# Rounding two pairs' low-rank parts together in the first step of an attention and expert layer

## The chip, the cores and the metric

One core of a Trainium2 chip runs the whole kernel in one launch. The metric is the device time of that launch in microseconds, lower is better. A kernel's time is the median of several runs.

## The reference, cut to what matters

The layer embeds 16 sequences of 128 tokens, adds a low-rank (LoRA) embedding of rank 16, runs gated linear attention with 4 heads, and then 8 experts, each of which sees its own 16 positions of each sequence:

```python
h  = base_weight.T[x] + lora_A[x] @ lora_B          # lookup of 272 floats per token
n  = layernorm(h)
q, k, v, g = n @ Wq, n @ Wk, n @ Wv, n @ Wg         # 256, 256, 512, 512 columns
gk = log_sigmoid(n @ gk_w1 @ gk_w2 + gk_b2) / 16    # gk_w1: 256 x 16, gk_w2: 16 x 256
b  = cumsum(gk, within chunks of 64)
o  = linear_attention(q * exp(b) * scale, k * exp(-b), v, causal)
h  = h + (rms_norm_per_head(o) * g_norm * silu(g)) @ Wo
h  = h + experts(layernorm(h))                      # silu(x @ w1) * (x @ w3) @ w2, 8 experts
```

All of it is float32. The kernel multiplies at that precision by splitting each operand into a rounded part and a remainder (`hi` of type float32r, `lo` = value minus `hi`), and by adding three products: hi by hi, lo by hi, hi by lo.

## The kernel before, in words

Every engine runs its own list of instructions, ordered by hand; semaphores tie the lists together. The 16 sequences are worked on in 8 pairs of 256 tokens. The attention part is a software pipeline of steps: in step `i` the pair `i+1` (`en`) is embedded, pair `i` (`fw`) goes through its projections, pair `i-1` (`bk`) through scores and values, and pair `i-2` (`cc`) through the output projection. Steps 0 to 2 and the last are written out, the others are a loop. Ahead of step 0 an opening embeds and normalizes pair 0. Behind the steps come the eight experts.

What bears on step 0:

- **Gathers.** POOL issues indirect DMAs: two for pair 0 into `open_G`, then two for pair 1 into `G` (`gather(1)`, L463), and in each step two more for the next pair (L405 to L416). `gather(2)` is issued in step 0 behind pair 1's layer-norm scale (`veps` L448, `rstd` L451).
- **The low-rank path of a pair.** TensorE transposes the 16 LoRA columns of `G` into `lr_ps[:, 0]` (`rank_transposes`, L1202) and projects the normalized tokens onto gk_w1's 16 columns into `lr_ps[:, 1]` (L1213). ScalarE rounds (copies) them into `lr_x` and copies the rounded part to a second block of rows (L580 to L582, L591 to L593); VectorE writes the remainder into a third (L872, L883). One matmul then makes the LoRA product (`lora`, L1185) or the gate's pre-activation `z` (`gates`, L1129), from which ScalarE (Abs, Exp, Ln, L543 to L547) and VectorE (L793) make `gk`.
- **Two roundings in step 0.** Pair 0's rank projection has its own semaphores (`opening["rank"]`, ...) and is rounded by itself; then, behind `log_sigmoid(0)`, pair 1's transposes are rounded in a second round. In every later step one copy takes both (`rank_parts`).
- **TensorE's list in step 0** is: rank projection, q and k, `gates(0)`, `rank_transposes`, `v_proj(0, 0)`, `lora` of pair 1, `output_gate(0, 0)`, the cumulative sum (`cum`, L1253), `v_proj(0, 1)`, `output_gate(0, 1)`; step 1 then begins with the transposes of pair 1's normalized tokens (L1175), scores, rank transposes and rank projection.
- **Bank 7** of the accumulator holds both `lora_ps` and `g_ps[0]`. So `output_gate(0, 0)` waits until VectorE has read the LoRA product into `Hres` (L892, semaphore `h_done`).
- **The projection weights** arrive in three DMAs and are rounded on ScalarE in three parts. VectorE makes the remainders of the first two (L722); the remainder of the gate's 512 columns is made on POOL (L467, `wa_g_lo_done`).
- **SP's list** issues the loads in the order attention weights, w_o (L312, which waits for both gathers of pair 1), expert 0 (L325 to L331), then, when all attention weights have their remainders (`wo_lo`, L941, is the last), expert 1.

Of the kernel before, what the change touches and what calls it, by code (L numbers as in the profile page):

```python
# [18 lines left out]
VOCAB, RANK = 8000, 16  # L19
# [6 lines left out]
KT = D // P  # L26
# [38 lines left out]
def layer_kernel(nc, ids, table, w_attn, w_o, low_rank, g_norm, w13, w2,  # L65
# [5 lines left out]
    with ctx:  # L71
# [74 lines left out]
        def lr_in_bank(b):  # L146
# [21 lines left out]
        wa_hi_done, wa_lo_done, ones_done = sem("wa_hi_done"), sem("wa_lo_done"), sem("ones_done")  # L168
        wa_g_lo_done = sem("wa_g_lo_done")
        lr_hi_done, lr_lo_done = sem("lr_hi_done"), sem("lr_lo_done")  # L170
# [31 lines left out]
        opening = {name: sem(f"opening_{name}") for name in  # L202
                   ("lrx", "lrx_hi", "lrx_dup", "lrx_lo", "lora", "h", "bn", "mv", "log", "rstd", "xn", "xt", "xhi",
                    "rank", "rank_hi", "rank_dup", "rank_lo")}
        closing = {name: sem(f"closing_{name}") for name in
# [44 lines left out]
        def rank_parts(i):  # L250

            parts = [p for p in range(2) if on(i + 1 - p) and not opened(i + 1 - p)]
            return slice(parts[0], parts[-1] + 1) if parts else None
# [41 lines left out]
        def _(sp):  # L295
# [38 lines left out]

            sp.wait_ge(wa_lo_done, 3)
            sp.wait_ge(wa_g_lo_done, 1)
            load_expert(1, 1)
# [44 lines left out]
        def _(pool):  # L382
# [58 lines left out]
            def step(i):  # L441
# [18 lines left out]
                if first_chunk(i):  # L460
# [3 lines left out]

            wa_raw = raw[1][:, 0:KT * WCOLS].rearrange("p (k n) -> p k n", k=KT)
            pool.wait_ge(wa_hi_done, 3)
            nc.gpsimd.tensor_tensor(wa_lo[:, :, WQK:WQKG], wa_raw[:, :, WQK:WQKG],  # L467
                                    wa_hi[:, :, WQK:WQKG].bitcast(f32), ALU.subtract).then_inc(wa_g_lo_done, 1)
            for i in range(3):
# [30 lines left out]
        def _(act):  # L500
# [68 lines left out]
            def step(i):  # L569
# [6 lines left out]
                if isinstance(i, int) and i == 0:  # L576
                    act.wait_ge(wa_v_in, 16)
                    copy(wa_hi[:, :, WQKG:], wa_raw[:, :, WQKG:]).then_inc(wa_hi_done, 1)
                    act.wait_ge(opening["rank"], 1)
                    copy(lr_x[0:RANK, 1, :], lr_ps[:, 1, :]).then_inc(opening["rank_hi"], 1)  # L580
                    act.wait_ge(opening["rank_hi"], 1)
                    copy(lr_x[2 * BLK:2 * BLK + RANK, 1, :], lr_x[0:RANK, 1, :].bitcast(f32)).then_inc(opening["rank_dup"], 1)  # L582
                    act.wait_ge(wa_g_in, 16)
                    copy(wa_hi[:, :, WQK:WQKG], wa_raw[:, :, WQK:WQKG]).then_inc(wa_hi_done, 1)
                    log_sigmoid(0)
                parts = rank_parts(i)
                if parts:
                    act.wait_ge(lrx_done, i + 2)
                    need(act, lora_done, least(i + 1, NP))
                    need(act, z_done, i)  # L590
                    copy(lr_x[0:RANK, parts, :], lr_ps[:, parts, :]).then_inc(lrx_hi_done, 1)  # L591
                    act.wait_ge(lrx_hi_done, i + 2)
                    copy(lr_x[2 * BLK:2 * BLK + RANK, parts, :], lr_x[0:RANK, parts, :].bitcast(f32)).then_inc(lrx_dup_done, 1)  # L593
                if first_chunk(i):
                    c = i - 2
                    act.wait_ge(raw13a_in[0], 16)
                    act.wait_ge(raw13b_in[0], 16)
                    act.wait_ge(raw2_in[0], 16)
                    copy(e_hi[:, first13(c)], raw[0][:, first13(c)]).then_inc(w13_hi_done, 1)
                    cols = first2(c)  # L600
                    copy(e_hi[:, cols], raw[0][:, cols]).then_inc(w2_hi_done, 1)
# [7 lines left out]
                if on(cc):  # L609
                    x2_high(cc)  # L610
                if on(fw) and not late(fw) and not opened(fw):
                    log_sigmoid(fw)
# [85 lines left out]
        def _(dve):  # L698
# [163 lines left out]
            def step(i):  # L862
# [6 lines left out]
                if isinstance(i, int) and i == 0:  # L869
                    wa_low(2, slice(WQKG, WCOLS))  # L870
                    dve.wait_ge(opening["rank_hi"], 1)
                    nc.vector.tensor_tensor(lr_x[BLK:BLK + RANK, 1, :], lr_ps[:, 1, :],  # L872
                                            lr_x[0:RANK, 1, :].bitcast(f32), ALU.subtract).then_inc(opening["rank_lo"], 1)
                    log_sigmoid(0)
                if on(bk):
# [5 lines left out]
                if parts:  # L881
                    dve.wait_ge(lrx_hi_done, i + 2)
                    nc.vector.tensor_tensor(lr_x[BLK:BLK + RANK, parts, :], lr_ps[:, parts, :],  # L883
                                            lr_x[0:RANK, parts, :].bitcast(f32), ALU.subtract).then_inc(lrx_lo_done, 1)
                if on(cc):
                    second_normed(cc)
# [23 lines left out]
                else:  # L910
                    if not opened(fw):
                        log_sigmoid(fw)
                    if on(bk):
# [114 lines left out]
        def _(pe):  # L1028
# [28 lines left out]
            def output_projection(j, t, wo_ps=wo_ps):  # L1057
                if isinstance(j, int) and j == 0:
                    pe.wait_ge(wa_lo_done, 3)

# [31 lines left out]
            def output_gate(j, t):  # L1092
                if isinstance(j, int) and j == 0:
                    pe.wait_ge(wa_g_lo_done, 1)
                if late(j):
# [24 lines left out]
            def gates(j):  # L1120
                if opened(j):
                    pe.wait_ge(opening["rank_dup"], 1)
                    pe.wait_ge(opening["rank_lo"], 1)
                else:
                    pe.wait_ge(lrx_dup_done, j + 2)
                    pe.wait_ge(lrx_lo_done, j + 2)
                need(pe, am_done, 2 * j - 1)
# [39 lines left out]
            def step(i):  # L1167
# [25 lines left out]
                if on(cc):  # L1193
                    output_projection(cc, 1).then_inc(wo_done, 1)
                def rank_transposes():
                    j = en
# [6 lines left out]
                    return last  # L1203

                if on(en) and not opened(fw):
                    rank_transposes()
                if on(fw):
                    j = fw
                    pe.wait_ge(xlo_done, j + 1)
                    if isinstance(j, int) and j == 0:  # L1210
                        pe.wait_ge(wa_lo_done, 1)
                    need(pe, silu_done, 2 * j)
                    split_mm(lr_ps[:, 1, :], weights(0, RANK), tokens(0, PT)).then_inc(  # L1213
                        opening["rank"] if opened(j) else lrx_done, 1)
                    need(pe, qg_done, j)
# [6 lines left out]
                    last.then_inc(k_done, 1)  # L1222
                if opened(fw):
                    gates(fw)
                    rank_transposes().then_inc(lrx_done, 1)
                elif on(en):
                    lora()
# [5 lines left out]
                if on(cc):  # L1233
                    xt2(cc)
                if on(fw) and not late(fw) and not opened(fw):
                    gates(fw)
                if on(fw):
                    j = fw
                    if not on(bk):
                        v_proj(fw, 0)  # L1240
                        lora()
                    if not late(fw):
                        output_gate(j, 0)
# [151 lines left out]
```

## Time and profile before

| | |
|---|---|
| median of 3 runs | 281.72 us (281.59 to 282.27) |
| the profiled execution | 282.63 us, of which the span of the trace is 279.8 us |
| TensorE matmul busy (PE) | 266.5 us, 95% of the span |
| VectorE busy (DVE) | 217.1 us, 78% |
| ScalarE busy (ACT) | 180.2 us, 64% |
| GpSimd busy (POOL) | 116.4 us, 42% |
| mean granted TensorE clock | 0.993 of full |

Times within the trace count from the start of the span. PEld is TensorE's loading of stationary operands, SP the engine that issues most DMAs. A matmul row's duration contains the pipeline's depth, so matmuls that follow each other start closer together than they are long; their pitch is read from start to start.

### The profile page before, as it was taken

Reading aid. Unit: us, or ns where it says so; the run is one execution under the profiler, and the core shown is the slowest. Engines: PE = TensorE matmul, PEld = TensorE weight load, DVE = VectorE, ACT = ScalarE, POOL = GpSimd, SP = SyncE. Lnnn points to the kernel's source line nnn. Section 1 sums busy time; section 2 is a strip of 40 time slices with the busy share of each in tenths; the row PEclk is TensorE's granted clock in tenths of the full one; section 3 lists DMA queues with packets and bytes.
Section 4 is the critical chain, followed back from the end, with each engine's and each line's share of the span. In section 5 each row is a group of like instructions: output and inputs, shape, how many; then the busy total and the mean of one; then the engine's idle time right before and its main releaser. Section 6 shows DMA issues by size and latency. Waiting matters only on the chain.

```text
span 279.8 us, 6207 instructions
## 1 busy us (share of the span) xinstructions
PE 266.5 (95%) x2012; PEld 242.6 (87%) x2012; DVE 217.1 (78%) x455; ACT 180.2 (64%) x360; POOL 116.4 (42%) x144
## 2 busy tenths in 40 slices
PE   6687999999999999999999899999999999999994
PEld 6566798988979889889899789999999999999993
DVE  3634857787797878887975877598999999899852
ACT  4472767575874884767759542477777777777631
POOL 5333134145253461351602233365566566566400
PEclk9997999999999999999999999999999999999999
DMA  4673552102103011021000002933849476550210
GB/s 125 176 272 159 137 225 33 46 2 41 40 1 62 15 25 52 0 40 37 0 10 30 0 6 86 378 117 106 287 153 312 178 246 190 203 189 0 75 39 37
DMA packets 11490, 28.89 MB, mean 103 GB/s; under 512 B 1392, under 2 KB 6000, under 8 KB 11472
## 3 DMA queue, kind: packets, MB, share of 16 engines
q1 hardware_dynamic: 10704, 26.44, 27.4%
q0 software_dynamic: 768, 2.23, 4.6%
q8 instruction: 9, 0.15, 0.2%
q14 instruction: 9, 0.07, 0.1%
HBM read 24.47 MB, written 4.19 MB: 102 GB/s over the span
## 4 chain that ended last, share of the span: by engine, by line
PE 82%; issue 7%; DVE 5%; ACT 3%; POOL 1%; DMA 1%; DVEq 0%; POOLq 0%
PE bank L1035 19%; PE bank L1037 17%; PE bank L1036 17%; PE bank L1326 5%; PE bank L1325 5%; PE bank L1088 4%; PE bank L1328 3%; PE bank L1141 3%; PE bank L1117 3%; PE bank L1253 2%; DMA og<-table,ids_ok 1%; PE bank L1175 1%; PE bank L1076 1%; DVE og L775 1%; ACT x_hi L502 1%
## 5 line engine op out<-in xcount | busy, mean ns | idle before, releaser
L491 POOL TENSOR_TENSOR e_lo<-raw,e_hi 128x512 fp32r<-128x512 f32 (+1 forms) x42 | 54.1, 1293 | 35.6 <-ACT e_hi L502 35.4
L1035 PE MATMUL bank<-x_hi,e_hi 128*128 (+1 forms) x176 | 49.9, 283 | 0.4 <-DVE x_lo L976 0.4
L1037 PE MATMUL bank<-x_hi,e_lo 128*128 (+1 forms) x176 | 48.9, 278 | 0.0
L1036 PE MATMUL bank<-x_lo,e_hi 128*128 (+1 forms) x176 | 48.9, 278 | 0.0
L502 ACT ACTIVATE e_hi<-raw 128x512 fp32r<-128x512 f32 (+2 forms) x96 | 46.9, 495 | 0.1
L1013 DVE TENSOR_TENSOR o_lo<-og,o_hi 128x256 fp32r<-128x256 f32 x40 | 33.8, 845 | 5.6 <-ACT o_hi L502 4.6
L1035 PEld LDWEIGHTS bank<-x_hi,e_hi 128*128 128x128 f32 x176 | 33.1, 188 | 1.5 <-DVE x_lo L976 0.6
L1036 PEld LDWEIGHTS bank<-x_lo,e_hi 128*128 128x128 f32 x176 | 33.1, 188 | 0.0
L1037 PEld LDWEIGHTS bank<-x_hi,e_lo 128*128 128x128 f32 x176 | 33.1, 188 | 0.0
L502 ACT ACTIVATE o_hi<-og 128x256 fp32r<-128x256 f32 (+1 forms) x48 | 20.1, 419 | 19.0 <-DVE og L1005 18.8
L984 DVE TENSOR_TENSOR e_lo<-raw,e_hi 128x256 fp32r<-128x256 f32 (+1 forms) x42 | 29.5, 703 | 0.0
L1326 PE MATMUL bank<-e_lo,o_hi 128*128 128x256 f32 (+1 forms) x96 | 28.5, 297 | 0.0
L1325 PE MATMUL bank<-e_hi,o_hi 128*128 128x256 f32 x96 | 28.0, 291 | 0.4 <-DVE o_hi L1013 0.4
L1035 PE MATMUL bank<-wa_hi,x_hi 128*128 128x512 f32 x64 | 27.2, 425 | 0.9 <-DVE Hres L892 0.9
L1037 PE MATMUL bank<-wa_hi,x_lo 128*128 128x512 f32 x64 | 25.8, 404 | 0.0
L1036 PE MATMUL bank<-wa_lo,x_hi 128*128 128x512 f32 x64 | 25.7, 402 | 0.0
L678 ACT ACTIVATE am<-bank 128x256 f32<-128x256 f32 (+1 forms) x48 | 18.0, 375 | 11.8 <-PE bank L1037 11.6
L1005 DVE TENSOR_TENSOR og<-am,bank 128x256 f32<-128x256 f32 (+1 forms) x48 | 19.9, 415 | 7.2 <-ACT am L678 6.4
L1035 PE MATMUL bank<-x_hi,wa_hi 128*128 128x256 f32 (+1 forms) x80 | 22.8, 285 | 0.4 <-DVE x_lo L858 0.3
L1037 PE MATMUL bank<-x_hi,wa_lo 128*128 128x256 f32 (+1 forms) x80 | 22.6, 283 | 0.0
L1036 PE MATMUL bank<-x_lo,wa_hi 128*128 128x256 f32 (+1 forms) x80 | 22.4, 280 | 0.0
L1328 PE MATMUL bank<-e_hi,o_lo 128*128 128x256 f32 x80 | 22.3, 279 | 0.0
(122 smaller groups left out, 688.4 us busy)
## 6 DMA issues: line engine op xcount, KB each, us to landing
raw<-w SPq DMA_DIRECT2D x16, 768.0 KB, 5.1
raw<-w SPq DMA_DIRECT2D x8, 640.0 KB, 5.3
scratch<-Hres SPq DMA_DIRECT2D x8, 256.0 KB, 2.1
sg<-scratch SPq DMA_DIRECT2D x8, 256.0 KB, 3.9
out<-v_sb SPq DMA_DIRECT2D x8, 256.0 KB, 2.7
raw<-w_attn SPq DMA_DIRECT2D x2, 512.0 KB, 5.4
raw<-w_attn SPq DMA_DIRECT2D x1, 528.0 KB, 3.8
raw<-w_o SPq DMA_DIRECT2D x1, 512.0 KB, 4.0
```

Source lines behind the costliest of these rows:

```text
L491: nc.gpsimd.tensor_tensor(e_lo[:, a:a + n], raw[1 - s][:, a:a + n], e_hi[:, a:a + n].bitcast(f32), ALU.subtract).then_inc(w13_lo_done, 1)
L502: return nc.scalar.activation(dst, src, ACT.Copy)
L678: nc.scalar.activation(s_act[0:r, w:w + ET], gu_ps[c % 3][0:r, 0:ET], ACT.Silu).then_inc(act_done, 1)
L984: nc.vector.tensor_tensor(e_lo[0:r, a:a + n], raw[1 - s][0:r, a:a + n], e_hi[0:r, a:a + n].bitcast(f32), ALU.subtract).then_inc(w2_lo_done, 1)
L1005: nc.vector.tensor_tensor(h32[0:r, w:w + ET], s_act[0:r, w:w + ET], up, ALU.mult).then_inc(mul_done, 1)
L1013: nc.vector.tensor_tensor(low, h32[0:r, w:w + ET], h_hi[0:r, w:w + ET].bitcast(f32), ALU.subtract).then_inc(hlo_done, 1)
L1035: mm(out, wh, xh, start=k == 0, stop=False)
L1036: mm(out, wh, xl, start=False, stop=False)
L1037: last = mm(out, wl, xh, start=False, stop=k == n - 1)
L1325: mm(y, h_hi[:, h], e_hi[:, a:a + D], start=c == 0, stop=False)
L1326: last = mm(y, h_hi[0:r, h], e_lo[0:r, a:a + D], start=False, stop=c == FC - 1)
L1328: last = mm(y, h_lo[:, h], e_hi[:, a:a + D], start=False, stop=False)
```

## The change

Pair 1's rank transposes move from behind `gates(0)` to directly behind pair 0's rank projection, ahead of q and k, and one semaphore stands for both. ScalarE and VectorE round both parts in one round (16 x 512 instead of 16 x 256 twice). `lora` of pair 1 goes ahead of `gates(0)` and `v_proj(0, 0)`. `log_sigmoid(0)` takes the place that it has in the other steps: on VectorE behind pair 1's `Hres` and its statistics, on ScalarE behind the gate's weight copy. The gate's weight remainder moves from POOL to VectorE, between the low-rank remainder and `Hres`.

```diff
@@ SP
-            sp.wait_ge(wa_lo_done, 3)
-            sp.wait_ge(wa_g_lo_done, 1)
+            sp.wait_ge(wa_lo_done, 4)
             load_expert(1, 1)
@@ rank_parts
-            parts = [p for p in range(2) if on(i + 1 - p) and not opened(i + 1 - p)]
+            parts = [p for p in range(2) if on(i + 1 - p)]
@@ POOL
             gather(1)
-            pool.wait_ge(wa_hi_done, 3)
-            nc.gpsimd.tensor_tensor(wa_lo[:, :, WQK:WQKG], wa_raw[:, :, WQK:WQKG],
-                                    wa_hi[:, :, WQK:WQKG].bitcast(f32), ALU.subtract).then_inc(wa_g_lo_done, 1)
@@ ACT step
                     act.wait_ge(wa_v_in, 16)
                     copy(wa_hi[:, :, WQKG:], wa_raw[:, :, WQKG:]).then_inc(wa_hi_done, 1)
-                    act.wait_ge(opening["rank"], 1)
-                    copy(lr_x[0:RANK, 1, :], lr_ps[:, 1, :]).then_inc(opening["rank_hi"], 1)
-                    act.wait_ge(opening["rank_hi"], 1)
-                    copy(lr_x[2 * BLK:2 * BLK + RANK, 1, :], lr_x[0:RANK, 1, :].bitcast(f32)).then_inc(opening["rank_dup"], 1)
-                    act.wait_ge(wa_g_in, 16)
-                    copy(wa_hi[:, :, WQK:WQKG], wa_raw[:, :, WQK:WQKG]).then_inc(wa_hi_done, 1)
-                    log_sigmoid(0)
                 parts = rank_parts(i)
                 if parts:
                     act.wait_ge(lrx_done, i + 2)
                     ...
                     copy(lr_x[2 * BLK:2 * BLK + RANK, parts, :], lr_x[0:RANK, parts, :].bitcast(f32)).then_inc(lrx_dup_done, 1)
+                if isinstance(i, int) and i == 0:
+                    act.wait_ge(wa_g_in, 16)
+                    copy(wa_hi[:, :, WQK:WQKG], wa_raw[:, :, WQK:WQKG]).then_inc(wa_hi_done, 1)
@@
-                if on(fw) and not late(fw) and not opened(fw):
+                if on(fw) and not late(fw):
                     log_sigmoid(fw)
@@ DVE step
                     wa_low(2, slice(WQKG, WCOLS))
-                    dve.wait_ge(opening["rank_hi"], 1)
-                    nc.vector.tensor_tensor(lr_x[BLK:BLK + RANK, 1, :], lr_ps[:, 1, :],
-                                            lr_x[0:RANK, 1, :].bitcast(f32), ALU.subtract).then_inc(opening["rank_lo"], 1)
-                    log_sigmoid(0)
@@
                     nc.vector.tensor_tensor(lr_x[BLK:BLK + RANK, parts, :], lr_ps[:, parts, :],
                                             lr_x[0:RANK, parts, :].bitcast(f32), ALU.subtract).then_inc(lrx_lo_done, 1)
+                if isinstance(i, int) and i == 0:
+                    wa_low(3, slice(WQK, WQKG))
@@
-                    if not opened(fw):
-                        log_sigmoid(fw)
+                    log_sigmoid(fw)
@@ PE, output_gate (output_projection waits for wa_lo_done 4 instead of 3)
                 if isinstance(j, int) and j == 0:
-                    pe.wait_ge(wa_g_lo_done, 1)
+                    pe.wait_ge(wa_lo_done, 3)
@@ PE, gates
-                if opened(j):
-                    pe.wait_ge(opening["rank_dup"], 1)
-                    pe.wait_ge(opening["rank_lo"], 1)
-                else:
-                    pe.wait_ge(lrx_dup_done, j + 2)
-                    pe.wait_ge(lrx_lo_done, j + 2)
+                pe.wait_ge(lrx_dup_done, j + 2)
+                pe.wait_ge(lrx_lo_done, j + 2)
@@ PE step (rank_transposes is renamed rank_of_next)
-                    split_mm(lr_ps[:, 1, :], weights(0, RANK), tokens(0, PT)).then_inc(
-                        opening["rank"] if opened(j) else lrx_done, 1)
+                    last = split_mm(lr_ps[:, 1, :], weights(0, RANK), tokens(0, PT))
+                    if opened(fw):
+                        last = rank_of_next()
+                    last.then_inc(lrx_done, 1)
@@
-                if opened(fw):
-                    gates(fw)
-                    rank_transposes().then_inc(lrx_done, 1)
-                elif on(en):
+                if on(en):
                     lora()
@@
-                if on(fw) and not late(fw) and not opened(fw):
+                if on(fw) and not late(fw):
                     gates(fw)
                 if on(fw):
                     j = fw
                     if not on(bk):
                         v_proj(fw, 0)
-                        lora()
```

## Rows read from the trace of the kernel before

**Rows 1.** Windows from 20.1 to 25.7: busy us (instructions) by engine, granted clock, DMA share, GB/s

```profile
20.10:21.70 1.60, 0.01 (x1) 0.05 (x1) 1.10 (x2) 1.54 (x4) 0.00 (x0) 1.00 0.99 407
21.70:23.00 1.30, 0.45 (x2) 0.26 (x3) 0.69 (x1) 0.00 (x0) 0.00 (x0) 1.00 1.06 434
23.00:25.70 2.70, 2.67 (x7) 2.12 (x8) 1.18 (x5) 0.00 (x0) 1.08 (x3) 0.52 0.25 99
```

**Rows 2.** Timeline of TensorE: start, us, engine, line, out<-in, [idle before <-releaser]

```profile
14.44 0.29 PE L1035 MATMUL bank<-x_hi,wa_hi 128*16 128x256 f32 x1 [0.26 <-DVE x_lo L858]
18.00 0.40 PE L1129 MATMUL bank<-lr_w,lr_x 81*128 81x256 f32 x2
18.38 0.48 PE L1035 MATMUL bank<-wa_hi,x_hi 128*128 128x512 f32 x1
21.68 0.47 PE L1185 MATMUL bank<-lr_w,lr_x 81*128 81x256 f32 x2 [1.65 <-DVE lr_x L883]
23.02 0.69 PE L1035 MATMUL bank<-wa_hi,x_hi 128*128 128x512 f32 x1 [0.87 <-DVE Hres L892]
25.65 1.48 PE L1253 MATMUL bank<-cum_w,gk 128*128 128x128 f32 x8
26.88 0.47 PE L1035 MATMUL bank<-wa_hi,x_hi 128*128 128x512 f32 x1
29.75 0.60 PE L1175 MATMUL bank<-ident,xn 128*128 128x128 f32 x4
32.40 0.29 PE L1035 MATMUL bank<-x_hi,wa_hi 128*16 128x256 f32 x1
```

**Rows 3.** Timeline of ScalarE, steps 0 and 1

```profile
15.35 0.37 ACT L502 ACTIVATE lr_x<-bank 16x256 fp32r<-16x256 f32 x1 [0.26 <-PE bank L1037]
16.20 1.06 ACT L502 ACTIVATE wa_hi<-raw 128x1024 fp32r<-128x1024 f32 x1
18.44 0.60 ACT L543 ACTIVATE lsig<-bank 128x512 f32<-128x512 f32 x1 [1.19 <-PE bank L1129]
...
27.16 0.60 ACT L623 ACTIVATE e_pos<-bank 128x512 f32<-128x512 f32 x1 [5.46 <-PE bank L1253]
...
33.30 0.59 ACT L502 ACTIVATE lr_x<-bank 16x512 fp32r<-16x512 f32 x1 [1.68 <-PE bank L1037]
33.92 0.63 ACT L502 ACTIVATE lr_x<-lr_x 16x512 fp32r<-16x512 f32 x1
```

**Rows 4.** Timeline of VectorE, opening to step 1

```profile
6.80 1.26 DVE L722 TENSOR_TENSOR wa_lo<-raw,wa_hi 128x1056 fp32r<-128x1056 f32 x1 [1.40 <-ACT wa_hi L502]
15.12 1.22 DVE L722 TENSOR_TENSOR wa_lo<-raw,wa_hi 128x1024 fp32r<-128x1024 f32 x1 [0.74 <-ACT wa_hi L502]
20.40 0.69 DVE L793 SCALAR_TENSOR_TENSOR gk<-bank,lsig 128x512 f32<-128x512 f32 x1 [3.61 <-ACT lsig L547]
22.19 0.69 DVE L892 TENSOR_TENSOR Hres<-G,bank 128x512 f32<-128x512 f32 x1 [0.65 <-PE bank L1185]
24.02 0.25 DVE L738 BATCH_NORM_AGGREGATE mv<-stats 128x2 f32<-128x6 f32 x2 [0.26 <-DVE stats L732]
29.00 0.74 DVE L937 TENSOR_SCALAR raw<-raw,gn_sb 128x1024 f32<-128x1024 f32 x1
31.65 0.69 DVE L866 TENSOR_TENSOR x_lo<-bank,x_hi 128x512 fp32r<-128x512 f32 x1
```

**Rows 5.** Timeline of POOL, opening and step 0

```profile
7.55 1.36 POOL L414 DMA_INDIRECT G<-table,ids_now  x1 [0.81 <-POOL ids_now L409]
17.34 2.40 POOL L467 TENSOR_TENSOR wa_lo<-raw,wa_hi 128x1024 fp32r<-128x1024 f32 x1 [7.18 <-ACT wa_hi L502]
27.85 0.95 POOL L414 DMA_INDIRECT G<-table,ids_now  x1 [0.30 <-issue]
```

**Rows 6.** DMA issues of the whole run: out<-in, queue, count, median us to landing

```profile
G<-table,ids_now POOLq DMA_INDIRECT x14, 3.6
```

**Rows 7.** Timeline of SP: the load that waits for both gathers of pair 1

```profile
15.16 0.37 SPq L312 DMA_DIRECT2D raw<-w_o  x1
```

More of the change, by code:

```diff
@@ L168, in layer_kernel @@
         wa_hi_done, wa_lo_done, ones_done = sem("wa_hi_done"), sem("wa_lo_done"), sem("ones_done")
-        wa_g_lo_done = sem("wa_g_lo_done")
         lr_hi_done, lr_lo_done = sem("lr_hi_done"), sem("lr_lo_done")
@@ L202, in layer_kernel @@
         opening = {name: sem(f"opening_{name}") for name in
-                   ("lrx", "lrx_hi", "lrx_dup", "lrx_lo", "lora", "h", "bn", "mv", "log", "rstd", "xn", "xt", "xhi",
-                    "rank", "rank_hi", "rank_dup", "rank_lo")}
+                   ("lrx", "lrx_hi", "lrx_dup", "lrx_lo", "lora", "h", "bn", "mv", "log", "rstd", "xn", "xt", "xhi")}
         closing = {name: sem(f"closing_{name}") for name in
@@ L463, in _ @@
             gather(1)
-            wa_raw = raw[1][:, 0:KT * WCOLS].rearrange("p (k n) -> p k n", k=KT)
-            pool.wait_ge(wa_hi_done, 3)
-            nc.gpsimd.tensor_tensor(wa_lo[:, :, WQK:WQKG], wa_raw[:, :, WQK:WQKG],
-                                    wa_hi[:, :, WQK:WQKG].bitcast(f32), ALU.subtract).then_inc(wa_g_lo_done, 1)
             for i in range(3):
@@ L1058, in output_projection @@
                 if isinstance(j, int) and j == 0:
-                    pe.wait_ge(wa_lo_done, 3)
+                    pe.wait_ge(wa_lo_done, 4)
                 if late(j):
@@ L1194, in step, with rank_of_next @@
                     output_projection(cc, 1).then_inc(wo_done, 1)
-                def rank_transposes():
+                def rank_of_next():
                     j = en
@@ L1205, in step @@
                 if on(en) and not opened(fw):
-                    rank_transposes()
+                    last = rank_of_next()
                 if on(fw):
@@ L1212, in step @@
                     need(pe, silu_done, 2 * j)
-                    split_mm(lr_ps[:, 1, :], weights(0, RANK), tokens(0, PT)).then_inc(
-                        opening["rank"] if opened(j) else lrx_done, 1)
+                    last = split_mm(lr_ps[:, 1, :], weights(0, RANK), tokens(0, PT))
+                    if opened(fw):
+                        last = rank_of_next()
+                    last.then_inc(lrx_done, 1)
                     need(pe, qg_done, j)
```

## The prediction

> **What bounds the kernel now.** I read the page's slices first: TensorE is 95% busy, and the one place where its digits and its clock both give way is the opening and step 0, the first tenth of the span. The chain of waits is no guide there: behind step 0 it holds one long piece of "issue", where it lost the thread. So I cut step 0 into windows. The reader is to see that TensorE does almost nothing from 20.1 to 21.7 us and little until 23.0, and that from 23.0 to 25.7 it is busy all the time but at 0.52 of its clock, that is at 1.2 instead of 2.4 GHz for nearly all of it [rows 1]. Then I read the engines' timelines, to see who holds TensorE in those two gaps. The first ends at 21.68 with the LoRA matmul of pair 1, the second at 23.02 with `output_gate(0, 0)` [rows 2]. Both are one chain: pair 1's second rounding stands on ScalarE behind Abs, Exp and Ln of pair 0 and on VectorE behind `gk`, which starts at 20.40 [rows 4]; only then come LoRA, `Hres` (22.19), and the gate, whose bank LoRA held. POOL's weight remainder, 17.34 to 19.74 [rows 5], is done by then, so it ends no wait before. From step 1 on TensorE is close to full, so what is won or lost in step 0 should be carried to the end.
>
> **The change part by part.** I follow the new order with durations of before, from the last unchanged instruction, the rank projection at 14.44 [rows 2].
>
> *TensorE, front.* From 14.44 to 18.00 stand 30 matmuls of 256 columns: a pitch of 0.119. The six of the rank projection are issued by 15.15; the two moved transposes follow. They wait for pair 1's gathers. SP's w_o load, which waits for the same two, was issued at 15.16 [rows 7], so the data is there just as TensorE asks: a wait of 0 to 0.1. For the two transposes I take 0.2 (between 0.14, what is left of 18.00 to 18.38 after two gate matmuls, and two pitches, 0.24 [rows 2]). q and k move from 15.15 to 15.35 and end at 15.35 + 24 x 0.119 = 18.2.
>
> *ScalarE.* The copy that started at 15.35 starts at 15.55 or 15.65. It now has 512 columns: copy and duplicate take from 33.30 to 34.55 in step 1 [rows 3], 1.25 instead of 0.85 (15.35 to 16.20). The gate's weight copy (1.06) runs from 16.85 to 17.9 instead of 16.20 to 17.26. A second copy and duplicate of 256 columns go away later.
>
> *VectorE.* The gate's remainder costs 1.22 there (the row of the same size at 15.12 [rows 4]) and not 2.40 as on POOL: 17.95 to 19.15, against 19.74 before. POOL gains nothing that anyone waits for. The price is on VectorE: `Hres` is queued behind it and starts at 19.2, though its LoRA product is ready: the rounded parts are there at 16.85 and 17.1, so `lora` follows k on TensorE at 18.2 without a wait. `Hres` moves from 22.19 to 19.2, that is 3.0 earlier, ends at 19.9 and is seen by TensorE at 20.0 (0.14 later, as 22.88 to 23.02 before).
>
> *TensorE, middle.* `lora` 18.2, `gates` 18.45, `v_proj(0, 0)` 18.7. Twelve matmuls of 512 columns stand between 26.88 and 29.75: a pitch of 0.239 [rows 2], six are 1.43, so v_proj ends at 20.1. `output_gate(0, 0)` needs the remainder (19.15) and `Hres` (20.0): both gaps are gone, and the gate ends at 21.55.
>
> *What is late next.* `cum` needs `gk`. On ScalarE Ln is ready 1.96 after Abs begins (18.44 to 20.40 [rows 3, 4]), and Abs begins 0.44 after the gates do: 18.9, so 20.85. But on VectorE `gk` now stands behind the statistics of `Hres`. The last of them begins 1.83 after `Hres` does and takes 0.25 [rows 4]: 21.03 to 21.28. `gk` takes 0.69 and ends at 21.95; `cum` starts at 22.05 instead of 25.65. TensorE stands for 0.5 in front of it. This is the wait that the change adds; behind `cum` are `v_proj(0, 1)`, `output_gate(0, 1)` and on ScalarE `e_pos`.
>
> *The clock.* Before, TensorE had stood 1.65 and 0.87 us shortly before the clock fell [rows 1, 2]; now there is one gap of 0.5, and I expect the clock to stay at 2.4 GHz. The gate's six matmuls took 25.65 - 23.02 = 2.63, at full clock 1.43; the clock alone is worth 1.2 there and some 0.3 in `cum` (1.48 for eight; four transposes of the same width took 0.60 at full clock, so eight are at most 1.2, and I take 1.05). So `cum` ends at 23.1, and `e_pos` starts there instead of at 27.16: 4.05 earlier.
>
> *Behind cum.* From `e_pos` on ScalarE's list is full up to step 1's token copy, VectorE's up to `x_lo` at 31.65. Nothing in these lists changes; they move as a block, and step 1's rank projection would come at 32.40 - 4.05 = 28.35 instead of 32.40.
>
> *The gathers.* One strand moves less. `gather(2)` hangs on the statistics, so on `Hres`: 3.0 earlier and not 4.05. Its second DMA is issued at 24.85 instead of 27.85 and lands 3.6 later [rows 5, 6]: 28.45 instead of 31.45. Before, that was early enough for two transposes (0.24) ahead of 32.40; now they begin at 28.5, and the rank projection behind them at 28.75. The gain is 32.40 - 28.75 = 3.65. The load of expert 0, which would slow these gathers, ends near 23.7 by the GB/s of its window [rows 1], before their data moves. Unknown is what a gather costs beside the VectorE work it now meets: nothing at best (28.35 is then the limit if it also lands 0.4 sooner: 4.05), at worst the whole of two operations, below.
>
> *A rule that speaks against it.* When pair 1's first gather was issued (7.55), a VectorE subtraction with two SBUF inputs ran from 6.80 to 8.06, and that issue took 1.36; the one at 27.85 took 0.95 [rows 4, 5]. The Trainium skill's "SBUF — State Buffer" (SBUF: two separate sides) says that GpSimd cannot write DMA descriptors while VectorE runs an fp32 copy from SBUF to SBUF that holds the port they share. These rows leave open whether that is so here; by it the gain would be the first rival's.
>
> *Nothing lost elsewhere.* SP waits for `wa_lo_done` 4, which is w_o's remainder, the last before as well. Fewer small copies on ScalarE and VectorE (0.8 and 0.4 us of work) lie in waits.
>
> Sum: 3.65, rounded to 3.6. It applies between like executions: the profiled one took 282.63, its span 279.8, and the median is 281.72. I take it off the median: 278.1. About 1.5 of it is the clock, the rest waits.
>
> **The rivals.**
>
> *The gather is locked out.* `gather(2)`'s second issue would run 24.85 to 25.8; w_o's scaling, at 29.00 before, moves with `e_pos` to 24.95, its rounding follows, and before they came after the issue [rows 4, 5]. If POOL can't write descriptors during these two (0.74 and about as much again), landing comes up to 1.4 later and the gain falls to 2.2: 279.5. For it: the 1.36. Against: that may be the first issue's own.
>
> *The clock falls after all*, in the gap before `cum` or before step 1's transposes. A stretch as in rows 1 costs about 1.6: the gain is 2.0, 279.7. Against: the two gaps, 0.5 and some 0.7, are apart and shorter than those before.
>
> *The gather is not the limit*: 4.05, 277.7.
>
> *The gain is not carried*, because something with its own time (a load) holds a later step: within 0.3% of 281.72. No wait of TensorE that I found behind step 1 points to a load.
>
> *Slower: the first gather is late.* The transposes now stand ahead of 24 matmuls of q and k, and ScalarE's copies behind them. Every microsecond that pair 1's gathers land after 15.15 delays q, k, the weight copy, the remainder, `Hres` and `gk` by one. It eats the gain at 15.15 + 3.6 = 18.75, and at 20 the kernel is 1.2 slower, 282.9. They share the DMA engines with a megabyte of weights. Against: they landed by 15.16, and nothing ahead of them in the queues changes.
>
> **How the numbers follow.** Chances: forecast 0.62 (277.6 to 278.7), gather not the limit 0.11, locked out 0.13, clock 0.06, not carried 0.04, slower 0.04. The range of 8 in 10, 277.3 to 279.5, holds the first two and most of the third. About 0.3% (0.85 us) is what a measurement can tell from no change: faster is the first four, 0.91 after a little for the unforeseen, same 0.05, slower 0.04.
>
> **What would show it.** In the trace after: a rank transpose at 15.2; no gap between k and the gate's end; `Hres` at 19.2; `cum` near 22.05 behind `gk`; the granted clock at 1.00 through 20 to 28; rank projection of step 1 near 28.75 with the gather ending the wait. It is wrong if the clock stays low in a stretch there, if the first transposes wait for more than 0.2, or if step 2 starts less than 3 us earlier than before.

## The result, and the profile after

The changed kernel takes 278.59 us (median of 4 runs, 277.91 to 279.12) against 281.94 us of the kernel before on the same chip: a ratio of 0.9877, 95% interval 0.9853 to 0.9900. That is 3.35 us by the medians, 2.8 to 4.1 by the interval. In a later set it was 278.03 against 281.74, a ratio of 0.9861 (0.9839 to 0.9884). The forecast was 278.1, in a range of 277.3 to 279.5.

The span fell from 279.8 to 276.5 us. TensorE's windows come first, the same three as in [rows 1] (busy us of PE, PEld, DVE, ACT, POOL; granted clock, DMA share, GB/s):

```profile
20.10:21.70 1.60, 1.60 (x8) 1.30 (x7) 1.21 (x6) 1.57 (x3) 0.00 (x0) 1.00 1.06 425
21.70:23.00 1.30, 1.17 (x8) 0.74 (x8) 0.62 (x2) 0.11 (x1) 1.07 (x3) 1.00 0.71 284
23.00:25.70 2.70, 2.70 (x15) 2.24 (x15) 2.24 (x5) 2.21 (x3) 1.57 (x3) 1.00 0.05 16
```

Both gaps are closed (ahead of `cum` 0.13 us of the middle window is left), and the clock is 1.00 where it was 0.52. Now the timeline of TensorE (start, us, line, out<-in, idle before), to lay beside [rows 2]:

```profile
14.94 0.29 PE L1021 MATMUL bank<-x_hi,wa_hi 128*16 128x256 f32 x1 [0.26 <-DVE x_lo L847]
...
15.65 0.38 PE L1184 MATMUL bank<-ident,G 128*16 128x128 f32 x2
...
18.72 0.41 PE L1167 MATMUL bank<-lr_w,lr_x 81*128 81x256 f32 x2
18.96 0.40 PE L1111 MATMUL bank<-lr_w,lr_x 81*128 81x256 f32 x2
...
20.60 0.39 PE L1021 MATMUL bank<-wa_hi,x_hi 128*128 128x512 f32 x1
...
22.27 1.16 PE L1234 MATMUL bank<-cum_w,gk 128*128 128x128 f32 x8
...
28.81 0.38 PE L1184 MATMUL bank<-ident,G 128*16 128x128 f32 x2 [0.55 <-issue]
28.94 0.36 PE L1021 MATMUL bank<-x_hi,wa_hi 128*16 128x256 f32 x1
```

And ScalarE, VectorE, POOL and SP of the same kernel, the rows that answer to [rows 3 to 7]:

```profile
14.13 0.37 SPq L310 DMA_DIRECT2D raw<-w_o  x1
16.07 0.59 ACT L495 ACTIVATE lr_x<-bank 16x512 fp32r<-16x512 f32 x1 [0.69 <-PE bank L1184]
17.34 1.06 ACT L495 ACTIVATE wa_hi<-raw 128x1024 fp32r<-128x1024 f32 x1
18.43 1.23 DVE L711 TENSOR_TENSOR wa_lo<-raw,wa_hi 128x1024 fp32r<-128x1024 f32 x1 [1.06 <-ACT wa_hi L495]
19.57 0.68 DVE L879 TENSOR_TENSOR Hres<-G,bank 128x512 f32<-128x512 f32 x1
21.56 0.66 DVE L782 SCALAR_TENSOR_TENSOR gk<-bank,lsig 128x512 f32<-128x512 f32 x1
23.47 0.60 ACT L612 ACTIVATE e_pos<-bank 128x512 f32<-128x512 f32 x1 [1.66 <-PE bank L1234]
25.22 0.95 POOL L411 DMA_INDIRECT G<-table,ids_now  x1 [0.30 <-issue]
25.30 0.75 DVE L923 TENSOR_SCALAR raw<-raw,gn_sb 128x1024 f32<-128x1024 f32 x1
27.97 0.69 DVE L855 TENSOR_TENSOR x_lo<-bank,x_hi 128x512 fp32r<-128x512 f32 x1
```

The reader should first set the two traces to one zero. In this execution the first load of weights came a microsecond later, and the rank projection began at 14.94 instead of 14.44; that is not the change's (in the changed kernel's second profile it began at 14.22). So I count from the rank projection of step 0. `Hres` came after 7.75 us before (22.19 - 14.44) and comes after 4.63; `e_pos` came after 12.72 and comes after 8.53; the rank projection of step 1 (32.40 before, 28.94 after, 0.13 behind the transposes at 28.81) came after 17.96 and comes after 14.00. What lies behind it takes as long as it did: 279.8 - 32.40 = 247.4, 276.5 - 28.94 = 247.6. Nothing is given back later.

The wait that stands in front of step 1 has changed hands. Before, its rank transposes had no wait and `x_lo` came last. Now they wait 0.55 at 28.81, and `x_lo` ended at 28.66. The profile names no releaser ("issue"), but by the trace the second gather of the third pair, issued at 25.22, landed 3.5 later, at 28.7; the other things that these transposes wait for, among them the second silu on ScalarE, had ended by 27.5.

### The profile page after: what moved, and what is told of

It reads as the page before. It is cut to its first block, busy times and chain, and to the rows that moved or that the text cites. A ratio compares the mean times of both kernels' runs of the same rounds, so it can differ in the third digit from the quotient of the medians.

```text
span 276.5 us, 6203 instructions
## 1 busy us (share of the span) xinstructions
PE 265.4 (96%) x2012; PEld 242.3 (88%) x2012; DVE 218.2 (79%) x455; ACT 179.7 (65%) x358; POOL 113.6 (41%) x143
## 4 chain that ended last, share of the span: by engine, by line
PE 79%; issue 5%; DVE 4%; ACT 3%; POOL 1%; DVEq 0%; POOLq 0%
PE bank L1021 18%; PE bank L1023 17%; PE bank L1022 17%; PE bank L1307 5%; PE bank L1306 5%; PE bank L1074 4%; PE bank L1309 3%; PE bank L1123 3%; PE bank L1103 3%; PE bank L1234 2%; PE bank L1157 1%; PE bank L1062 1%; DVE og L764 1%; ACT x_hi L495 1%; PE bank L1111 1%
## 5 line engine op out<-in xcount | busy, mean ns | idle before, releaser
L495 ACT ACTIVATE o_hi<-og 128x256 fp32r<-128x256 f32 (+1 forms) x48 | 20.1, 419 | 18.9 <-DVE og L991 18.7
L1021 PE MATMUL bank<-wa_hi,x_hi 128*128 128x512 f32 x64 | 26.6, 415 | 0.0
```

What stands on the lines that cost most here:

```text
L495: return nc.scalar.activation(dst, src, ACT.Copy)
L1021: mm(out, wh, xh, start=k == 0, stop=False)
```

## The experiments

One number per profile tells most of them apart: the stage from the rank projection of step 0 to that of step 1, split at the start of `Hres`. "Step 0 at" is the start of the first of the two in the profiled execution. "Late" is the time that the first rank transposes came later than directly behind the rank projection (0.71 after its start), which only the kernels that moved them can show.

| kernel | step 0 at | late | Hres after | Hres to step 1 | stage | ratio to before (95%) |
|---|---|---|---|---|---|---|
| before | 14.44 | - | 7.75 | 10.21 | 17.96 | 1 |
| e2 remainder on VectorE alone | 14.34 | - | 7.75 | 10.12 | 17.87 | 1.0009 (0.9993-1.0025) |
| e3 idle matmuls, too many | 14.32 | - | 8.78 | 9.77 | 18.55 | 1.0027 (1.0018-1.0036) |
| e6 idle matmuls, fitted | 14.22 | - | 7.76 | 9.64 | 17.40 | 0.9991 (0.9970-1.0012) |
| e7 order of log_sigmoid alone | 14.27 | - | 5.87 | 9.23 | 15.10 | 0.9901 (0.9879-0.9924) |
| after | 14.94 | 0 | 4.63 | 9.37 | 14.00 | 0.9877 (0.9853-0.9900) |
| after again | 14.22 | 0.30 | 4.94 | 9.20 | 14.14 | 0.9861 (0.9839-0.9884) |
| e1 remainder back on POOL | 14.29 | 0.29 | 4.52 | 9.76 | 14.28 | 0.9881 (0.9863-0.9899) |
| e4 gather issued 2.7 later | 14.88 | 0 | 4.63 | 9.26 | 13.89 | 0.9865 (0.9837-0.9894) |
| e5 gate's weights first | 14.32 | 1.01 | 5.51 | 9.56 | 15.07 | 0.9866 (0.9848-0.9883) |
| e8 gather issued 6.1 later | 14.97 | 2.89 | 9.64 | 9.59 | 19.23 | 1.0002 (0.9979-1.0025) |
| e9 step 1's strands | 14.69 | 1.11 | 5.74 | 8.94 | 14.68 | 0.9868 (0.9843-0.9893) |

**The gate's remainder back on POOL** (the reordering without the move; the semaphores that follow it are left out here):

```diff
-                if isinstance(i, int) and i == 0:            # VectorE
-                    wa_low(3, slice(WQK, WQKG))
+            pool.wait_ge(wa_hi_done, 3)                      # POOL, behind gather(1)
+            nc.gpsimd.tensor_tensor(wa_lo[:, :, WQK:WQKG], wa_raw[:, :, WQK:WQKG],
+                                    wa_hi[:, :, WQK:WQKG].bitcast(f32), ALU.subtract).then_inc(wa_g_lo_done, 1)
```

> The changed kernel with the gate's weight remainder back on POOL (the reordering alone). Theory A (the reordering carries the whole gain, because it brings Hres and with it gather(2) and cum forward; the remainder's engine is covered): Hres comes 0.4 us earlier than in the changed kernel, the gate about 0.2 us later (POOL's 2.40 us end near 20.8 when counted from a rank projection at 14.94), cum within 0.1 us, gather(2) 0.4 us earlier, and step 1's rank projection then waits for x_lo instead of the gather, 0.2 us earlier. Time: 3.3 to 3.7 us faster than before, as the changed kernel or 0.2 us better. Theory B (the shorter remainder on VectorE is a part of the gain): the gate and everything behind it come 1.2 us later than in the changed kernel, so 2.2 us faster than before.

278.29 against 281.47, ratio 0.9881: the whole gain without the move, and no 1.2 us lost. POOL's remainder does end a wait now, but a short one, in e1's timeline:

```profile
18.12 2.40 POOL L466 TENSOR_TENSOR wa_lo<-raw,wa_hi 128x1024 fp32r<-128x1024 f32 x1 [7.98 <-ACT wa_hi L501]
18.81 0.69 DVE L883 TENSOR_TENSOR Hres<-G,bank 128x512 f32<-128x512 f32 x1 [1.80 <-PE bank L1171]
20.58 0.49 PE L1025 MATMUL bank<-wa_hi,x_hi 128*128 128x512 f32 x1 [0.17 <-POOL wa_lo L466]
22.07 1.05 PE L1238 MATMUL bank<-cum_w,gk 128*128 128x128 f32 x8
28.57 0.29 PE L1025 MATMUL bank<-x_hi,wa_hi 128*16 128x256 f32 x1 [0.30 <-DVE x_lo L861]
```

The gate is late by 0.17, `Hres` is 0.11 sooner though the first transposes came 0.29 late, and step 1 waits for `x_lo` and no longer for the gather. The two cancel. Where the remainder is made is worth nothing that these runs resolve.

**The move alone**, in the kernel before:

```diff
-            pool.wait_ge(wa_hi_done, 3)                      # and its tensor_tensor on POOL
+                    dve.wait_ge(wa_hi_done, 3)               # VectorE, behind rank_lo, ahead of log_sigmoid(0)
+                    nc.vector.tensor_tensor(wa_lo[:, :, WQK:WQKG], wa_raw[:, :, WQK:WQKG],
+                                            wa_hi[:, :, WQK:WQKG].bitcast(f32), ALU.subtract).then_inc(wa_g_lo_done, 1)
```

> The kernel before with only the gate's weight remainder moved to VectorE (behind pair 0's rank remainder, ahead of its gk). Theory A: the remainder ends 1.2 us earlier but ended no wait, VectorE is idle there, gk stays where it was: no change, within 0.2 us. Theory B: POOL's long operation held something back (its own gather issue or VectorE's port): 0.5 to 1.2 us faster than before.

281.72 against 281.47, 1.0009 (0.9993 to 1.0025): no change, as theory A had it. `Hres` comes after 7.75 as before. Both ways round, the second half of the change does nothing that these runs resolve.

**The clock by itself.** The kernel before, with idle matmuls in the two gaps so that the clock holds:

```diff
                         v_proj(fw, 0)
+                        keep_warm(13, bank[2])
                         lora()
+                        keep_warm(9, bank[2])
```

> The kernel before with 13 and 9 idle matmuls put into TensorE's two gaps of step 0 (ahead of and behind the LoRA matmul), so that the clock does not fall; no wait is taken away. Theory A (in step 1 the gather of the third pair is next in line, 0.65 us behind x_lo, and it hangs on Hres, which stands before the clock falls): the gate takes 1.4 us instead of 2.6 and cum comes 1.2 to 1.5 us earlier, but the gather lands when it did, TensorE waits for it in step 1, and the rank projection there gains only 0.6 to 0.8 us: 0.7 us faster than before. Theory B (the clock is a term of its own, as the prediction had it): 1.5 us faster than before.

282.3 against 281.47: slower, which neither theory gave. The cause is their number: each idle matmul is an fp32 product and takes two passes (its rows count 26 for 13 and 18 for 9), so they took about twice the time of the gaps and pushed the LoRA matmul back. In e3:

```profile
19.76 3.06 PE L1051 MATMUL bank<-ident 128*128 128x128 f32 x26
22.58 0.48 PE L1185 MATMUL bank<-lr_w,lr_x 81*128 81x256 f32 x2
22.90 2.17 PE L1051 MATMUL bank<-ident 128*128 128x128 f32 x18
```

The LoRA matmul starts 8.26 after the rank projection instead of 7.24. With 6 and 4:

> The kernel before with 6 and 4 idle matmuls in TensorE's two gaps of step 0 (each is two passes of 0.11 us, so 1.3 and 0.9 us, a little less than the gaps; the earlier run had twice as much as fits and pushed the LoRA matmul back by 0.9 us). Theory A (in step 1 the gather of the third pair is next in line, 0.65 us behind, and hangs on Hres, which stands before the clock falls): the gate takes 1.4 us instead of 2.6, cum comes 1.2 us earlier, but step 1's rank transposes wait for the gather and the rank projection there gains 0.6 to 0.8 us: 0.7 us faster than before. Theory B (the clock is a term of its own, as the prediction had it): 1.5 us faster.

281.24 against 281.74, 0.9991 (0.9970 to 1.0012): at most 0.85 us, so not the 1.5 of theory B; 0.7 lies in the interval, as does nothing at all. The trace decides. In e6:

```profile
21.98 0.69 DVE L892 TENSOR_TENSOR Hres<-G,bank 128x512 f32<-128x512 f32 x1 [0.66 <-PE bank L1185]
22.82 0.47 PE L1035 MATMUL bank<-wa_hi,x_hi 128*128 128x512 f32 x1
24.30 1.05 PE L1255 MATMUL bank<-cum_w,gk 128*128 128x128 f32 x8
27.23 0.74 DVE L937 TENSOR_SCALAR raw<-raw,gn_sb 128x1024 f32<-128x1024 f32 x1
27.63 1.18 POOL L414 DMA_INDIRECT G<-table,ids_now  x1 [0.30 <-issue]
31.48 0.38 PE L1202 MATMUL bank<-ident,G 128*16 128x128 f32 x2 [1.30 <-issue]
```

The gate takes 1.48 instead of 2.63 [rows 2], and `cum` begins 10.08 after the rank projection instead of 11.21: the clock is worth 1.1 there, as reckoned. Then TensorE stands 1.30 at step 1's transposes, for a gather that hangs on `Hres`, which the clock had not touched. Of the 1.1 and the 0.4 in `cum`, the stage keeps 0.56. Some 0.2 of what is lost goes to the gather's issue, which, now beside w_o's scaling, takes 1.18 instead of 0.95 [rows 5].

**One part of the reordering.** In the kernel before, only `log_sigmoid(0)` moves, behind pair 1's rounding on ScalarE and behind pair 1's statistics on VectorE:

```diff
                     copy(wa_hi[:, :, WQK:WQKG], wa_raw[:, :, WQK:WQKG]).then_inc(wa_hi_done, 1)
-                    log_sigmoid(0)
@@
-                if on(fw) and not late(fw) and not opened(fw):
+                if on(fw) and not late(fw):
                     log_sigmoid(fw)
@@ VectorE
-                    log_sigmoid(0)
@@
-                    if not opened(fw):
-                        log_sigmoid(fw)
+                    log_sigmoid(fw)
```

> The kernel before with one part of the change: log_sigmoid(0) moves behind pair 1's rounding on ScalarE and behind pair 1's statistics on VectorE. The rank transposes stay behind gates, the two roundings stay two, lora stays behind v_proj, the remainder stays on POOL. Theory A (the gain is what Hres gains, with the 0.65 us of slack of the gather behind it): lora comes right behind v_proj, Hres 1.7 to 1.9 us earlier, the gather as much, gk on VectorE is the next limit of cum; step 1's rank projection 2.3 to 2.6 us earlier: 2.5 us faster than before, so two thirds of the gain without moving a transpose. Theory B (the transposes' place and the one rounding are the change; without them Abs, Exp and Ln come 0.85 us later and eat it): 0 to 1 us faster.

279.06 against 281.74, 0.9901: 2.8 us faster by the ratio. `Hres` comes after 5.87, 1.88 sooner, and the stage is 2.86 shorter: theory A, and 0.3 more than it gave. In e7:

```profile
20.14 0.69 DVE L890 TENSOR_TENSOR Hres<-G,bank 128x512 f32<-128x512 f32 x1 [0.84 <-PE bank L1182]
20.98 0.47 PE L1032 MATMUL bank<-wa_hi,x_hi 128*128 128x512 f32 x1 [0.87 <-DVE Hres L890]
22.85 1.16 PE L1250 MATMUL bank<-cum_w,gk 128*128 128x128 f32 x8 [0.24 <-DVE gk L792]
29.23 0.38 PE L1199 MATMUL bank<-ident,G 128*16 128x128 f32 x2 [0.39 <-issue]
```

So two thirds or more of the gain (2.8 of the 3.9 in the same set) need no transpose moved and no rounding joined: it is enough that pair 1's rounding no longer stands behind Abs, Exp, Ln and `gk` of pair 0. The gap of 0.87 ahead of the gate is still there, and the clock stayed at 1.00. The remaining 1.0 us (a stage of 15.10 against 14.14 in the same set) falls to the rest of the reordering, which is the transposes' and `lora`'s places and the one rounding; no run parts these.

**A later gather of pair 1**, the slower rival. First a memset on POOL ahead of `gather(1)`:

```diff
+            nc.gpsimd.memset(e_lo[:, 0:3072].bitcast(f32), 0.0).then_inc(late_sem, 1)
+            pool.wait_ge(late_sem, 1)
             gather(1)
```

> The changed kernel with a POOL memset of 3072 columns (unused until the experts) ahead of pair 1's gather, so that it lands later by the memset's time, some 1.5 to 3 us. Theory A (the moved transposes stand ahead of q and k, and ScalarE's list behind them, so lateness costs one for one): TensorE waits at the first rank transposes, and step 1's rank projection comes later than in the changed kernel by the same time, from the moment at which TensorE asks (0.71 us behind the rank projection's start). A landing 2 us late costs 2 us. Theory B (the 0.5 us gap ahead of cum and the slack of the gate absorb it): the first 0.5 us or more cost nothing.

278.34 against 281.74, 0.9865: no loss, and no test of either theory, for the landing hardly moved and TensorE did not have to wait for it (late 0). In e4:

```profile
6.71 2.66 POOL L461 MEMSET e_lo<- 128x3072 f32 x1
...
11.71 0.95 POOL L412 DMA_INDIRECT G<-table,ids_now  x1 [0.30 <-issue]
...
15.35 0.37 SPq L311 DMA_DIRECT2D raw<-w_o  x1
```

Issued at 11.71 instead of 8.98 to 9.48, the second gather landed at 15.35, 3.6 later; in the kernel before, issued at 9.21, it took until 15.16 [rows 7]. SP had issued two weight loads, a megabyte together, at 9.11 and 9.54 (9.27 and 9.69 before); that they are what holds the gather is argued from these times, not shown. A second memset of 4096 columns moves it:

> The changed kernel with a second POOL memset (4096 columns more, unused until the experts) ahead of pair 1's gather. The first delay, 2.66 us of issue, moved the landing hardly at all (15.3 instead of 14.1 to 15.2, where the weights' load lets it through); this one, some 3.5 us more, must: issued near 14.2 and 15.5, landing near 19. Theory A (lateness costs one for one from the moment at which TensorE asks, near 15.2, and eats the gain at a landing of 18.75): the first transposes come near 19, Hres, cum and step 1's rank projection 3.5 to 4 us later than in the changed kernel, and if the clock falls in the gap of nearly 4 us, up to 1.7 us more: 0 to 2 us slower than before. Theory B (later slack absorbs part): at least 1 us faster than before.

282.29 against 281.82, 1.0002 (0.9979 to 1.0025): the whole gain is gone, as theory A had it. In the profiled execution the transposes came 2.89 late, and the stage is 5.23 longer than in the changed kernel. In e8, the second memset and VectorE's normalization beside it, TensorE, and one window behind the wait:

```profile
9.22 3.52 POOL L463 MEMSET e_lo<- 128x4096 f32 x1
11.71 1.49 DVE L834 TENSOR_SCALAR xn<-Hres,mv,rstd 128x256 f32<-128x256 f32 x2
...
18.57 0.58 PE L1189 MATMUL bank<-ident,G 128*16 128x128 f32 x2 [2.71 <-issue]
...
24.07 0.50 PE L1172 MATMUL bank<-lr_w,lr_x 81*128 81x256 f32 x2
```

```profile
18.60:24.10 5.50, 5.50 (x27) 5.42 (x28) 1.91 (x2) 2.27 (x3) 0.00 (x0) 0.50 0.83 280
```

After 2.7 us of standing the clock was at 1.2 GHz through all of q and k, and the 24 matmuls took 5.3 instead of 2.9. This execution, 283.54, is not typical of the ten. It and the longest, 283.86, have the lowest mean clock, 0.985; two with a clock of 1.000 took 281.23 and 281.38; the others lie between, 281.29 to 282.46. By the median the delay costs about 4 us against the changed kernel of the other sets. The edit also did more than delay the gather: VectorE's two normalizations of pair 0 began at 11.71 beside the second memset (11.70 in the changed kernel's second profile) and ended at 13.20, 0.46 behind the memset's end, where they take 0.38 and 0.41 otherwise. So the rank projection came at 14.97 instead of 14.22. The stage, counted from there, leaves this out.

**What is next in line.** Two tries to go further. e5 puts ScalarE's copy of the gate's weights ahead of the rounding, and its remainder on VectorE directly behind the value weights':

> The changed kernel with ScalarE's copy of the gate's weights ahead of the low-rank rounding (in the 0.7 us in which ScalarE waits for the rank transposes) and its remainder on VectorE directly behind the one of the value weights, so no longer between the low-rank remainder and Hres. Theory A (VectorE's order behind the remainder sets Hres, gk, cum and the gather): Hres comes 0.4 us earlier, cum 0.2 us, gather(2) 0.4 us, and step 1's rank projection 0.3 to 0.4 us earlier than in the changed kernel: 3.7 us faster than before. Theory B (ScalarE's Ln, or the low-rank rounding that now comes 0.4 to 1.2 us later, sets them): no gain over the changed kernel or up to 0.3 us worse, 3.1 to 3.4 us faster than before.

277.83 against 281.47, 0.9866. In its profiled execution both weight loads kept ScalarE waiting, and pair 1's gather kept TensorE waiting:

```profile
14.36 1.06 ACT L495 ACTIVATE wa_hi<-raw 128x1024 fp32r<-128x1024 f32 x1 [0.55 <-DMA raw<-w_attn]
16.04 0.38 PE L1182 MATMUL bank<-ident,G 128*16 128x128 f32 x2 [0.85 <-issue]
16.14 1.06 ACT L495 ACTIVATE wa_hi<-raw 128x1024 fp32r<-128x1024 f32 x1 [0.72 <-DMA raw<-w_attn]
```

That execution is also its slowest, 278.96; the other three are 277.78 to 277.87. It is not told apart from the changed kernel, nor theory A from theory B. e9 works on step 1: indices ahead of the scale on POOL, w_o's scaling into VectorE's gap, tokens ahead of the second silu on ScalarE:

```diff
+                    if not on(i - 1):
+                        gather(j + 1, issue=False)      # ids_now ahead of veps and rstd
...
+                    if isinstance(i, int) and i == 1:
+                        silu(0, 1)                      # behind step 1's x_hi instead of in step 0
...
+                    if opened(fw):                      # wo_raw scaled and rounded behind gk
```

> The changed kernel with what the runs show next in line taken away: POOL copies the third pair's indices ahead of pair 1's layer-norm scale, so that its gather is issued 0.9 us earlier; w_o's scaling and rounding on VectorE go into its gap behind gk; ScalarE rounds step 1's tokens ahead of silu of the second half. Theory A (step 1's rank projection is held by the gather first, by x_lo 0.3 us behind it): the gather lands 0.9 us earlier, x_lo comes 0.45 us earlier, and the rank projection 0.5 to 0.7 us earlier than in the changed kernel, 4.0 us faster than before. Theory B (another wait is right behind, scores or the gate's silu): 0 to 0.2 us better than the changed kernel, 3.4 to 3.7 us faster than before.

278.39 against 281.82, 0.9868: nothing measurable beyond the changed kernel. In its profile pair 1's gather made TensorE wait again (1.11 late), and the 0.9 us that the early indices should have saved became less, because the third pair's first issue now runs beside w_o's rounding and takes 1.51 instead of 1.08:

```profile
23.77 0.69 DVE L910 CAST wo_hi<-raw 128x1024 fp32r<-128x1024 f32 x1
23.91 1.51 POOL L412 DMA_INDIRECT G<-table,ids_now  x1
```

From `Hres` on the stage is 0.3 to 0.4 shorter than in the changed kernel, which the runs don't resolve.

**The changed kernel again**, beside e4, e6 and e7:

> The changed kernel again, on the chip of these runs, so that they can be compared with it: 3.2 to 3.6 us faster than before by both theories.

278.03 against 281.74, 0.9861: 3.9 us by the ratio, 3.3 to 4.5 by its interval. No kernel that ran is faster than this one by more than the runs' uncertainty.

## Why the prediction was right, and where it was not

*The time and the strand that sets it.* The forecast gain was 3.6; the two sets gave 3.5 and 3.9 by their ratios. Each interval is 1.2 to 1.3 us wide, so that the middle agrees to 0.1 is in part luck. The path was the one foretold: `Hres` at 4.76 behind the rank projection (19.2 - 14.44) against 4.63 measured, `cum` 7.61 against 7.33, `e_pos` 8.66 against 8.53, and the gather of the third pair as the last wait, 14.3 against 14.00. The gap ahead of `cum`, 0.5 in the forecast, was 0.3 by the same count (21.75 + 0.24 to 22.27). That step 1 would be held by the gather, and not by `x_lo`, is what kept the sum from being 4.05. The last column but two of the table shows it to hold in general: where the gather ends the wait, step 1 comes 9.2 to 9.6 after `Hres`, in kernels whose `Hres` differs by 5 us.

*The clock as a term.* "About 1.5 of it is the clock, the rest waits" does not hold as a sum of parts. The 1.5 is real where it stands (1.1 in the gate, 0.4 in `cum`, e6), but with nothing else changed the stage gets 0.56 from it, because the gather hangs on `Hres`, ahead of the slow stretch. Seen from the other end it is worth more, by an estimate that no run tested: with the 1.5 put back into the changed kernel `e_pos` would come 10.0 after the rank projection instead of 8.53, and step 1, which in the kernel before came 5.24 behind `e_pos` (27.16 to 32.40), 15.3 after it instead of 14.00, so 1.3 later. Of the 3.96 by which the stage shrank, 3.12 is `Hres` and 0.84 is the slack that the gather had against `x_lo` (0.65 in the prediction). By these sums the clock is needed so that `cum` does not become the limit; it is no addend.

*The gate's remainder.* It was priced as 1.22 instead of 2.40, with nobody waiting for POOL and `Hres` paying for the new place on VectorE. e2 bears out the first. In e1, less the 0.29 by which its transposes were late, `Hres` comes 0.4 sooner than in the changed kernel, which bears out the second. The prediction did not say that the reordering would do as well without the move; e1 shows that it does.

*The one rounding.* The prediction did not part the gain among the transposes' place, the one rounding and the place of `log_sigmoid(0)`. e7 shows that the place of `log_sigmoid(0)` carries about 2.8 of the 3.5 to 3.9 us.

*The gather locked out.* In the changed kernel the second issue (25.22) began 0.08 ahead of w_o's scaling (25.30), in the order forecast, and both took what they take alone, 0.95 and 0.75: the rival did not come. But its mechanism exists, and the prediction's doubt, whether the 1.36 of pair 1's first issue was that issue's own, is settled by the traces. In the changed kernel this issue began ahead of VectorE's subtraction, and it took 0.98:

```profile
7.70 0.98 POOL L411 DMA_INDIRECT G<-table,ids_now  x1 [0.81 <-POOL ids_now L406]
7.79 1.26 DVE L711 TENSOR_TENSOR wa_lo<-raw,wa_hi 128x1056 fp32r<-128x1056 f32 x1 [2.60 <-ACT wa_hi L495]
```

In the nine profiles in which the subtraction was already running it took 1.19 to 1.62 and ended 0.84 to 0.86 behind the subtraction's end (before: 8.91 against 8.06 [rows 4, 5]). Later issues show the same: 1.18 in e6, where the scaling had begun 0.40 earlier, and 1.51 instead of 1.08 in e9, where the rounding had begun 0.14 earlier. What the scaling costs when it begins second depends on when: 0.08 or 0.09 into the issue, nobody paid (both profiles of the changed kernel, e4, e7); 0.3 in, the issue took 1.17 and 1.18 (e5, e8); 0.5 in, the scaling took 0.93 and 0.97 (e1, e3). So the price was 0.2 to 0.65 us on one or the other, not the 1.4 of the rival, which took both operations whole. The Trainium skill's "SBUF — State Buffer" (SBUF: two separate sides) says in its box on DVE and DMA that GpSimd cannot write DMA descriptors while VectorE runs an fp32 copy from SBUF to SBUF; e9's issue beside the rounding, 0.43 longer, agrees.

*The slower rival.* Its mechanism is right and its place in the path is real: pair 1's gather lands just when TensorE asks. By SP's w_o load it was there at 14.1 to 15.4 in most profiles and at 16.0 and 16.5 in two, and there TensorE stood about a microsecond. A wait of more than 0.2 was to be a sign that the prediction is wrong; in the changed kernel's two profiles the transposes were 0 and 0.30 late, and the gain was there in both. The price of one for one fits where the clock held: e8's transposes came at 18.57, 3.34 later than in the changed kernel's second profile (15.23), and its two executions at a clock of 1.000 took 3.2 and 3.35 longer than that kernel's median (they are of another set, and their own landings are not on record). What the price left out is the clock: it fell in the wait of the profiled execution, which cost 2.4 more in q and k, so that there the stage is 5.23 longer, and the gain, which was to be eaten at 18.75, was gone by the median.

*The clock falling after all* did not happen: 1.00 through step 0 in the changed kernel's two profiles and in e1, e4, e5 and e9, and also in e7, where a gap of 0.87 stayed.

## What to carry to other kernels

When a low-clock stretch and a wait lie in one place, ask what the next limit hangs on before adding the two: here it hung on an instruction ahead of the slow stretch, and holding the clock alone gave the profiled stage a third of what the low clock cost. Where two chains share an engine in order, put first the short one that releases a DMA or another engine's queue; the move of one function in two lists was worth more than the rest of the change. A transfer that becomes the new head of a queue should be priced one for one and, where the wait is long enough for the clock to fall as in e8, with what stands behind it at the lower clock on top.

## What the runs showed of the hardware that was not expected

- A gather's time to landing is not a constant of the gather: issued at 9.21 it took 5.9 us to SP's next load at 15.16, issued at 11.71 it took 3.6 to 15.35. Here 2.5 us of earlier issue bought 0.2. Among the other profiles it took 5.1 where it was issued ahead of the weight loads (8.98 against 9.36, the changed kernel), and 6.7 and 6.9 where it came 0.3 to 0.4 behind their start (e5, e9).
- An fp32 matmul of 128 by 128 shows as two rows in the trace, 0.11 us each; an fp32 transpose of the same size as one.
- A gap of 0.87 us and one of 0.24 in e7, one of 0.95 in e9 and one of 1.30 in e6 left the clock at 2.4 GHz (granted 1.00 in the stretches behind them); 1.65 and 0.87 in the kernel before, and 2.7 in e8, were followed by 1.2 GHz.
- An indirect gather's issue that begins while VectorE subtracts two operands in SBUF (128x1056) ends 0.84 to 0.86 us behind the subtraction, in nine profiles of nine; begun 0.09 ahead of it, it takes 0.98.
- A POOL memset (3.52 us, e8) and VectorE's normalization beside it: the normalization ended 0.46 us behind the memset's end, 1.49 for the two that take 0.38 and 0.41 in the changed kernel.
